# Row-sum adds split by early and late tiles between GpSimd and VectorE, without a merge, in a fused attention and expert kernel

## What was changed

Pool adds tiles 0 to 6, VectorE 7 to 11, the latter four steps behind in batches 0 to 6 and so behind the maxima. The merge of the two sums is gone: `row_sums` makes the sums of both accumulators in four groups of 32 output rows, and VectorE adds the two small results before the reciprocal. Expert splits are dealt 6 2 2 2 2 2 2 6 to the batches instead of 3 each, with three places for the raw weights. The context product stands at step 17 instead of 21, the reciprocals at 10 instead of 11, P*V of one tile at every odd step instead of two at every fourth, and the norm of the first two token tiles in batch 7 instead of 6.

```diff
-NORM_AT = 16
+NORM_AT = 4
+HIGH_AT = [(8, 10, 12, 16, 18, 20)] + [(8, 12)] * 6 + [(4, 6, 8, 10, 12, 14)]
+LOW_AT = [(10, 12, 14, 18, 20, 22)] + [(10, 15)] * 6 + [(6, 8, 10, 12, 14, 16)]
+LOADS = {0: [1], 1: [2, 3], 3: [4], 4: [5], 6: [6, 7]}
-POOL_TILES = [0, 1, 2, 4, 6, 8, 10]
+POOL_TILES = [0, 1, 2, 3, 4, 5, 6]
 DVE_TILES = [t for t in range(KT_N) if t not in POOL_TILES]
-    return (10, 12, 14) if c == 0 else (7, 9, 12) if c < 7 else (6, 8, 10)
-    return (13, 21, 23) if c == 0 else (9, 21, 23) if c < 7 else (9, 12, 14)
...
+            def load_expert(e):
+
+                if e == 1:
+                    sp.wait_ge(q_spread, 6 * 16)
+                if 2 <= e < EXPERTS - 1:
+                    sp.wait_ge(w_lo_ready, W_PARTS * (e - 1))
+                if e == EXPERTS - 1:
+                    sp.wait_ge(w_hi_ready, W_PARTS * 5 + 1)
+                    sp.wait_ge(st_made, STEPS * 4)
+                sp.dma_start(raw_of(e), w_exp[e]).then_inc(in_raw[e % 2], 16)
...
                 sp.wait_ge(sum_saved, b + 1)
-                for j in range(2):
-                    sp.dma_start(sums_thin[64 * j:64 * j + 64, :], sums[64 * j:64 * j + 1, :]).then_inc(sum_thin, 16)
+                for i in range(2):
+                    for j in range(2):
+                        row = 64 * i + 32 * j
+                        sp.dma_start(sums_thin[64 * j:64 * j + 64, i, :], sums[row:row + 1, :]).then_inc(sum_thin, 16)
...
-                    if k == 1 and not first(n, c):
+                    if k == 3 and not first(n, c):
                         save_ctx(n, c - 1)
-                    if c == 6 and k == NORM_AT:
+                    if c == 7 and k == NORM_AT:
                         norm(0)
...
-            def merge(n, c):
-
-                b = 2 * n + c
-                dve.wait_ge(pool_added, POOL_ADDS * (b + 1))
-                dve.wait_ge(dve_added, DVE_ADDS * (b + 1))
-                nc.vector.tensor_tensor(acc_dve[c % 2], acc_dve[c % 2], acc_pool[c % 2], ALU.add).then_inc(sum_merged, 1)
...
             def reciprocals(n, c):
                 b = 2 * n + c
-                dve.wait_ge(sum_thin, 32 * (b + 1))
-                nc.vector.reciprocal(recip_thin[:], sums_thin[:]).then_inc(recip_done, 1)
+                dve.wait_ge(sum_thin, 64 * (b + 1))
+                link(nc.vector.tensor_tensor(sum_whole[:], sums_thin[:, 0, :], sums_thin[:, 1, :], ALU.add))
+                nc.vector.reciprocal(recip_thin[:], sum_whole[:]).then_inc(recip_done, 1)
...
             def body(n, c):
-                for k in range(STEPS + 2):
+                behind = 4 if has_next(n, c) else 2
+                for k in range(STEPS + behind):
                     if has_next(n, c):
                         for i in max_chunks_at(k):
                             reduce_chunk(n, c + 1, i)
-                    if k >= 2 and (k - 2) // 2 in DVE_TILES:
-                        add(n, c, (k - 2) // 2, k % 2)
-                    if k == 11 and not first(n, c):
+                        if k == 19:
+                            maxima(n, c + 1)
+                    if k >= behind and (k - behind) // 2 in DVE_TILES:
+                        add(n, c, (k - behind) // 2, k % 2)
+                    if k == 10 and not first(n, c):
                         reciprocals(n, c - 1)
-                    if k in low_at(c):
-                        w_low(n, c, low_at(c).index(k))
-                    if k == 21 and not first(n, c):
+                    if k in LOW_AT[c]:
+                        w_low(split_at(c, LOW_AT)[k])
+                    if k == 17 and not first(n, c):
                         context(n, c - 1)
...
-                    if k == 19 and has_next(n, c):
-                        maxima(n, c + 1)
-                    if c == 6 and k == 1:
-                        dve.wait_ge(x1_ready, 2)
-                        norm((0, 1))
                     if c == 7:
-                        if k == 6:
+                        if k == 1:
+                            dve.wait_ge(x1_ready, 2)
+                            norm((0, 1))
+                        if k == 8:
                             normalise((0, 1), 1, xn2)
...
-                merge(n, c)
...
-                            last = nc.tensor.matmul(at[j][64:65, lo - HALF * j:hi - HALF * j], mx16[:, r:r + 1],
+                            last = nc.tensor.matmul(at[j][64:128, lo - HALF * j:hi - HALF * j], mx16[:, r:r + 1].to_broadcast([128, 64]),
...
             def row_sums(n, c):
 
                 b = 2 * n + c
-                pe.wait_ge(sum_merged, b + 1)
-                for j in range(2):
-                    last = nc.tensor.matmul(AUX[0][64 * j:64 * j + 64, 0:HALF], ones[0:KP, :], acc_dve[c % 2][:, j, :],
-                                            start=True, stop=True)
+                pe.wait_ge(dve_added, DVE_ADDS * (b + 1))
+                pe.wait_ge(pool_added, POOL_ADDS * (b + 1))
+                for i, acc in enumerate((acc_dve, acc_pool)):
+                    for j in range(2):
+                        at = 64 * i + 32 * j
+                        last = nc.tensor.matmul(AUX[0][at:at + 32, 0:HALF], ones[0:KP, 0:32], acc[c % 2][:, j, :],
+                                                start=True, stop=True)
...
-                    if k == 1 and not first(n, c):
-                        pv(n, c - 1, KT_N - 2)
-                        pv(n, c - 1, KT_N - 1)
-                    if k % 4 == 1 and k >= 5:
+                    if k in (1, 3) and not first(n, c):
+                        pv(n, c - 1, KT_N - 2 + k // 2)
+                    if k % 2 == 1 and k >= 5:
                         pv(n, c, t - 2)
-                        pv(n, c, t - 1)
...
-            row_sums(0, 7)
+            last_sums()
```

More of the change, by code:

```diff
@@ L54 @@
 W_PARTS = 3
+HIGH_AT = [(8, 10, 12, 16, 18, 20)] + [(8, 12)] * 6 + [(4, 6, 8, 10, 12, 14)]
+LOW_AT = [(10, 12, 14, 18, 20, 22)] + [(10, 15)] * 6 + [(6, 8, 10, 12, 14, 16)]
+W_COLS = EW // W_PARTS
+LOADS = {0: [1], 1: [2, 3], 3: [4], 4: [5], 6: [6, 7]}
 FIRST_ORDER = [0, 4, 1, 2, 3, 5, 6]
@@ L70, in max_chunks_at, with split_at @@
     return [c for c in range(CHUNKS) if 3 + c * 17 // CHUNKS == k]
-def high_at(c):
-    return (10, 12, 14) if c == 0 else (7, 9, 12) if c < 7 else (6, 8, 10)
-def low_at(c):
-    return (13, 21, 23) if c == 0 else (9, 21, 23) if c < 7 else (9, 12, 14)
+def split_at(c, steps):
+    return {steps[c][i]: sum(len(steps[b]) for b in range(c)) + i for i in range(len(steps[c]))}
 def fold_on_act(s, p):
@@ L140, in build @@
         stage_q = G[:, 4480:7168].rearrange("p (n b s) -> p n b s", n=PAIRS, b=REST)
-        raw_w = G[:, 8960:8960 + EW]
+        raw_even = G[:, 8960:8960 + EW]
+        raw_odd = W[:, 6144 - EW:6144]
+        raw_last = Q_hi[:, 0:2 * EW].bitcast(F32)
         xn1 = G[0:TP, 9728:10752].rearrange("p (i d) -> p i d", i=TT)
@@ L149, in build @@
         sums = sb("sums", [128, HALF])
-        sums_thin = sb("sums_thin", [128, 7])
+        sums_thin = sb("sums_thin", [128, 2, 7])
+        sum_whole = sb("sum_whole", [128, 7])
         recip_thin = sb("recip_thin", [128, 7])
@@ L207, in out_bank @@
             return AUX[u % 2] if u >= TWO_OUT else AUX[0]
-        in_x, in_wkr, in_wqr, in_kcq, in_vfold, in_kv0, in_kv1, in_kv2, in_kvs, in_cs, in_gate, in_experts = (
-            sem("in_" + n) for n in ("x", "wkr", "wqr", "kcq", "vfold", "kv0", "kv1", "kv2", "kvs", "cs", "gate", "experts"))
+        in_x, in_wkr, in_wqr, in_kcq, in_vfold, in_kv0, in_kv1, in_kv2, in_kvs, in_cs, in_gate = (
+            sem("in_" + n) for n in ("x", "wkr", "wqr", "kcq", "vfold", "kv0", "kv1", "kv2", "kvs", "cs", "gate"))
+        in_raw = [sem(f"in_raw_{name}") for name in ("even", "odd")]
         in_wq = [sem(f"in_wq_{half}") for half in ("first", "second")]
@@ L225, in build @@
             sem(n) for n in ("st_made", "exp_done", "pv_done", "ctx_saved", "dve_added", "pool_added"))
-        sum_merged, w_hi_ready, w_lo_ready, sum_made, sum_saved, sum_thin, recip_done, recip_rowed, recip_wide, last_recip, ctx_ready, proj_made, x1_ready = (
-            sem(n) for n in ("sum_merged", "w_hi_ready", "w_lo_ready", "sum_made", "sum_saved", "sum_thin", "recip_done", "recip_rowed", "recip_wide", "last_recip",
+        w_hi_ready, w_lo_ready, sum_made, sum_saved, sum_thin, recip_done, recip_rowed, recip_wide, last_recip, ctx_ready, proj_made, x1_ready = (
+            sem(n) for n in ("w_hi_ready", "w_lo_ready", "sum_made", "sum_saved", "sum_thin", "recip_done", "recip_rowed", "recip_wide", "last_recip",
                              "ctx_ready", "proj_made", "x1_ready"))
@@ L238, in batches, with raw_of, w_part @@
                 body(0, c)
+        def raw_of(e):
+            return raw_last if e == EXPERTS - 1 else raw_odd if e % 2 else raw_even
+        def w_part(flat, part):
+            return flat[:, part * W_COLS:(part + 1) * W_COLS]
         def first(n, c):
@@ L294, in copy_k @@
```

(58 more changed lines are left out.)

## The program it belongs to

```python
x = x + xattn(layernorm(x), ctx)          # x (8, 56, 256), ctx (8, 1500, 64)
    # q_r = (x Wq^T) w_kc_q W_qr ; k_r = rope(ctx) W_kr
    # attn = softmax(q_r . k_r) ; ctx_c = attn @ rope(ctx)
    # out = (ctx_c w_kc_kv) Wo^T
x = x + moe(layernorm(x))
    # silu(x Ws1) * (x Wsg) Ws2 + sum over top 3 of w_e * (silu(x W1e) * (x Wge)) W2e
```

## Where the time went without the edit

| | |
|---|---|
| time, median of 3 | 351.8 us (351.63 to 352.03) |
| profiled execution | 350.62 us, span 348.5 us |
| TensorE busy | 321.9 us, 92% |
| VectorE busy | 264.5 us, 76% |
| ScalarE busy | 192.0 us, 55% |
| Pool busy | 195.3 us, 56% |
| chain that ended last | TensorE 52%, VectorE 27%, transfers 9%, issue 8% |
| Pool's adds (L415) | 96 of 1289 ns |
| VectorE's adds (L748) | 64 of 1021 ns |
| VectorE's reductions (L722) | 168 of 670 ns |

### Its profile

One profiled execution on the slowest core, in us unless ns is written; L12 is line 12 of the kernel. 1 busy time (PEld: TensorE's weight loads), 2 busy tenths in 40 slices (PEclk: granted clock), 3 DMA queues, 4 the chain that ended last, 5 costly groups with the idle time before them and its releaser, 6 DMA issues.

```text
span 348.5 us, 7243 instructions
## 1 busy us (share of the span) xinstructions
PE 321.9 (92%) x2789; PEld 194.4 (56%) x2789; DVE 264.5 (76%) x462; ACT 192.0 (55%) x383; POOL 195.3 (56%) x161
## 2 busy tenths in 40 slices
PE   6989999999998998999889899888999998999995
PEld 6867554444443444445335354333345477999995
DVE  1466776797998899599799779969974787564864
ACT  2354665756756757457566565735766534345331
POOL 9314959685995995966898696536555500000000
PEclk9999999999999999999999999989999999999999
DMA  8999529934074164234516506331723400000100
GB/s 241 230 307 347 151 63 238 228 53 149 12 24 124 38 22 88 78 14 16 160 6 22 154 6 22 60 105 7 23 92 13 16 2 1 2 1 2 28 2 26
DMA packets 15090, 27.65 MB, mean 79 GB/s; under 512 B 4070, under 2 KB 10662, under 8 KB 14832
## 3 DMA queue, kind: packets, MB, share of 16 engines
q1 hardware_dynamic: 15056, 27.19, 41.3%
HBM read 17.99 MB, written 0.46 MB: 53 GB/s over the span
## 4 chain that ended last, share of the span: by engine, by line
PE 52%; DVE 27%; DMA 9%; issue 8%; SPq 2%; ACT 1%; DVEq 0%; ACTq 0%
DVE mx_part L722 12%; PE bank L1097 11%; PE bank L1200 8%; DVE G L748 6%; PE bank L1071 6%; PE bank L1214 5%; DMA W<-in_wq 5%; PE bank L1230 5%; PE bank L1232 5%; PE bank L1117 4%; DMA recip<-recip_row 3%; DVE G L755 2%; PE bank L1036 2%; PE bank L1106 2%; DVE W L765 1%
## 5 line engine op out<-in xcount | busy, mean ns | idle before, releaser
L415 POOL TENSOR_TENSOR G<-G 125x448 f32<-125x448 f32 x96 | 121.5, 1289 | 58.9 <-ACT G L612 58.7
L612 ACT ACTIVATE G<-bank 125x448 f32<-125x448 f32 x192 | 100.3, 549 | 74.8 <-PE bank L1232 73.4
L722 DVE TENSOR_REDUCE mx_part<-bank 128x1 f32<-128x500 f32 x168 | 105.3, 670 | 28.3 <-PE bank L1071 28.1
L1097 PE MATMUL bank<-G,V 125*64 125x448 f32 x384 | 81.0, 543 | 0.0
L1071 PE MATMUL bank<-K_both,Q_hi 128*64 128x500 f16 (+1 forms) x315 | 61.0, 381 | 13.9 <-DVE mx_part L722 13.5
L1230 PE MATMUL bank<-Q_hi,K_both 128*64 128x448 f16 (+1 forms) x384 | 69.1, 356 | 1.6 <-ACT G L612 0.5
L1232 PE MATMUL bank<-Q_lo,K_hi 128*64 128x448 f16 (+1 forms) x384 | 68.5, 353 | 0.0
L748 DVE TENSOR_TENSOR G<-G 125x448 f32<-125x448 f32 x64 | 64.0, 1021 | 4.5 <-ACT G L612 4.2
L1071 PEld LDWEIGHTS bank<-K_both,Q_hi 128*64 128x64 f16 (+1 forms) x315 | 18.3, 108 | 45.7 <-DVE mx_part L722 38.4
L1097 PEld LDWEIGHTS bank<-G,V 125*64 125x64 f32 x384 | 26.6, 138 | 27.7 <-issue 18.9
L1200 PE MATMUL bank<-kv,W 128*128 128x224 f16 x384 | 39.3, 259 | 0.0
(11 more groups left out here) (118 smaller groups left out, 345.7 us busy)
## 6 DMA issues: line engine op xcount, KB each, us to landing
G<-in_w_exp SPq DMA_DIRECT2D x8, 768.0 KB, 6.2
V<-roped SPq DMA_DIRECT2D x8, 336.0 KB
W<-in_wq SPq DMA_DIRECT2D x4, 512.0 KB, 16.6
W<-in_wo SPq DMA_DIRECT2D x1, 2048.0 KB, 10.4
kv<-in_ctx SPq DMA_DIRECT2D x1, 1680.0 KB
recip<-recip_row SPq DMA_DIRECT2D x14, 112.0 KB, 7.9
W<-in_kcq SPq DMA_DIRECT2D x1, 1536.0 KB, 13.1
K_hi<-K_both SPq DMA_DIRECT2D x8, 187.5 KB, 6.2
```

Of the source, the lines that this page charges most:

```text
L415: nc.gpsimd.tensor_tensor(to, a, Pr[:, (2 * t + j) % RING, :], ALU.add).then_inc(pool_added, 1)
L612: nc.scalar.activation(Pr[:, k % RING, :], ST[k % 3][0:KP, 0:HALF], ACT.Exp, scale=1.0 / QS)\
L722: nc.vector.tensor_reduce(mx_part[:, r, q:q + 1], MX[(c + i) % 2][:, 0:MXC], X_AXIS, ALU.max).then_inc(mx_read, 1)
L1097: last = nc.tensor.matmul(PV[64 * j:64 * j + 64, 0:HALF], V[c % 2][:, t, :], Pr[:, (2 * t + j) % RING, :], start=(t == 0), stop=(t == KT_N ...
```

## Timing with the edit

Run time went up by 10.2%.

The changed kernel took 388.0 us (median of 4, 386.04 to 389.86) beside 351.91 us for the kernel before: a ratio of 1.1016, interval 1.095 to 1.1082.

A forecast was written before the change was run, and what follows sets the result against it. The prediction took TensorE and VectorE, feeding each other in the attention part, as the bound. From 351.8 us it took 2.8 (norm) and 1.1 (last merge) and added 0.6 (steady batches): 348.5 us, range 341 to 356.

The forecast's parts named there:

- the gain set against this wait: Attention batches: work taken off VectorE and P*V in halves let TensorE gain 2 to 2.5 us a batch.
- the price of the move: Context product at step 17: VectorE stands still about 3 us in each of seven batches, 2.5 us of each counted as TensorE's.
- the steady batches: Steady attention batches together: the gain about eaten up by the wait for the reciprocals, net +0.6 us.
- The way to the other side: Step 17: 4 us wait all reaches TensorE, lowers its clock; six batches lose 1.3 us each; about 356 us; slower 0.30.
- Pool keeps its twelve adds and has room for them: Attention batches: Pool's number of adds stays at twelve and Pool has room for them; no time given.
- The norm moved to batch 7: Layer norm leaves the start of batch 6, where TensorE idled 2.84 us; no maxima wait behind it in batch 7: -2.8 us.
- the last merge: The last merge of the two sums, which stood in the chain, goes away: -1.1 us.

## Review

### Why the prediction was wrong

The prediction was 348.5 us, 341 to 356, with 0.63 for faster; the change made the kernel 10% slower, 388.0 instead of 351.9 us.

**The main cause of the slowdown** is the context product at step 17. It stands on VectorE ahead of the last two chunks and the maxima, and its reciprocals come by two steps of small transfers that take some 11 to 12 us together. VectorE stood for them 18.7 us in all. In five batches this reached TensorE, which stood 13.1 us for the maxima behind the product (0.2 us in the whole kernel before) and then worked at the lower clock for some us. With this product alone put back to step 21 the changed kernel took 365.7 us, so its place has 22 of the 36 us; with it alone moved to 17 the old kernel took 380.5 us.

**The step of the prediction that failed is the gain set against this wait.** The prediction took 2.5 us in each of seven batches, 17.5 us, as the price of the move, and let 2 to 2.5 us a batch be gained by the merge that is gone, the missing split, the adds behind the maxima and P*V in halves, so that the steady batches came out at +0.6 us. By these terms the changed kernel without the move should have taken 348.5 - 17.5 = 331.0 us. It took 365.7 us. Of the 39.5 us between prediction and measurement, 34.7 us are there, and 4.8 us in the price of the move (22.3 instead of 17.5 us). The six steady batches, from the row sums at step 5 of one batch to the next, show it (us; TensorE's busy and idle time in them):

| kernel | six batches | busy | idle |
|---|---|---|---|
| before | 173.1 | 159.8 | 13.3 |
| the whole change | 199.3 | 171.0 | 28.3 |
| the change, product back at 21 | 182.2 | 162.2 | 20.0 |
| the same, reciprocals at 13, product at 25 | 176.5 | 160.0 | 16.5 |
| before, product alone at 17 | 200.6 | 167.3 | 33.3 |

The change without the move should have shortened these six batches by 12 to 15 us; it lengthened them by 9.1 us. There was hardly room for the gain: TensorE idled 13.3 us in them before, 2.2 us a batch, so a gain of 2 to 2.5 us a batch asked for all of its idle time to go.

**What came instead of the gain** was in part a new wait. The reciprocals at step 10 wait for the row sums' transfers. In the changed kernel these landed in 4.3 and 4.6 us (medians) in the batches in which two experts' weights had been issued ahead of them on the same queue, in 2.8 and 2.9 us with one, and in 1.9 us with none; that there are four of them instead of two isn't what makes them late, then. VectorE stood for them in three batches, 6.2 us, TensorE paused 3.2 to 3.8 us behind each, and its clock fell behind each pause. With the reciprocals at 13 and the context product at 25 this wait is gone, and the time fell from 365.7 to 360.6 us. VectorE still stood 14.8 us for the reciprocals' way back, but with the maxima ahead of it, and TensorE had no wait for the maxima.

**The price of the move** was named for the right reason: about 3 us of wait on VectorE in each of seven batches, of which measured were 18.7 / 7 = 2.7 us. It came out at 2.8 us a batch in the six steady ones, near the 2.5 us of the sum, but not by the way of the sum, which had it as idle time alone and named the clock only for the other side. Of the 17.0 us that the move costs there (199.3 against 182.2 us), about 8 us are TensorE's idle time and about 9 us are longer busy time at the lower clock. In the batch looked at, a pause of 3.09 us was followed by 6 us at 0.72 of the clock, 1.7 us more. That the size came near is luck in part: too much idle time and no clock. Another 5.1 us of the move's cost lie behind step 5 of batch 7, where the product waited 5.4 us. In the old kernel the move alone cost 27.5 us in the six batches, since VectorE waited longer for each product (4.3 us). The parts don't add up, then, but in neither order does the rest of the change gain: it costs 13.8 us with the product at 21 and 7.5 us with it at 17. The way to the other side had the clock and put its worst case at 356 us, 32 us too low, since it kept the same gain.

**"Pool keeps its twelve adds and has room for them" was right for Pool and left VectorE's splits out.** Pool's seven tiles in a row leave fewer gaps, and VectorE's operations on SBUF took longer beside them: the low parts read from `G` took 1399 ns each instead of 775 ns, and one, put at step 13 of batch 0, took 6.45 us. VectorE's adds, now behind Pool's, gained more than that (617 instead of 1021 ns, 64 of them), so on balance its busy time fell; what hurt was where the slow low parts stood. The reductions, which read PSUM, took 673 ns as before. The splits cost time in batch 0, where the first low part, three steps earlier than before, waited 4.3 us for the query transfers and TensorE paused for 4.13 us. With the product at 21 and the splits of batch 0 later as well, the first low part met Pool instead, and TensorE paused for 5.38 us (368.9 us against 365.7 us without that move, intervals overlapping).

**The norm moved to batch 7** was to save 2.8 us, and the last merge 1.1 us. The batches around the norm's old place bear this out in part: with the other waits mostly gone (the kernel of 360.6 us), batches 5 and 6, from row sums to row sums, took 56.8 us against 59.9 us before. But batch 7 has six splits, the norm, two loads of activation tables on ScalarE (1.28 us each) and the reciprocals in one line, and the rest behind its step 5 stayed 3.1 us longer than before. Which of these has the 3.1 us wasn't shown.

**What stays open:** of the 36 us, 22 are the context product's place and 5 to 7 those of the reciprocals and the context product after it. The last 7 to 9 us (10 us between the two profiled spans) weren't isolated. They lie in batch 0 (3.5 us), in the six batches (3.4 us) and behind step 5 of batch 7 (3.1 us), by the marks of the trace. Whether P*V in halves or the missing merge are worth anything by themselves was not run, nor what the matmuls that turn the maxima into a row cost now that they fill 64 rows instead of one (their weight loads took 109 instead of 84 ns, the matmuls 218 ns as before).

### What to carry to other kernels

Before you let TensorE gain by work taken off another engine, look at how long TensorE is idle in that stage: the gain can hardly be larger than that, here 2.2 us a batch, unless its own work gets shorter too. Ahead of a consumer that waits for a transfer, count the steps from its producer: a move to an earlier step of an in-order engine is safe only if the transfer has landed by then, and everything behind it on that engine inherits the wait. With the product behind the maxima VectorE waited nearly as long for the transfers (14.8 us), and TensorE no longer waited for the maxima. Price a pause of TensorE with the slow stretch behind it, here 1.7 us on top of 3.1 us, and once for each batch in which it recurs. When GpSimd's work is packed without gaps, look at what VectorE reads from SBUF in the same stretch: one kind of operation took 1399 instead of 775 ns here without any change of its own.

### What the runs showed of the hardware

- The reciprocals' way back is two transfers of 1.8 KB each, 1.8 us in the chain, and then two of 112 KB each, 9.3 us. Each of the latter spreads one row to 64 partitions and lands 6.4 to 9.4 us after its issue, with the same median of 7.9 us in both kernels. It isn't the amount of data alone that sets this: expert weights of 768 KB landed in 5.9 us (median).
- In the kernel after, the transfers of the row sums (1.8 KB each) landed in 1.9 us with no expert weights issued ahead of them in the batch, in 2.8 and 2.9 us with one load of 768 KB and in 4.3 and 4.6 us with two. In the kernel before they landed in 1.8 us (median) with one such load ahead, which in the batch looked at had been issued 5.2 us earlier; in batch 4 of the kernel after it was 3.0 us.
- Behind pauses of TensorE of 2.0, 2.0, 2.5, 3.1 and 3.5 us for the maxima the clock fell to the lower level for some us. A pause of 1.8 us at 131.0 us of the same kernel had no lower clock behind it, nor had one of 2.0 us with the product at 21.
- A VectorE instruction with two SBUF inputs took 6.45 instead of 0.68 us beside several GpSimd instructions that followed without a gap, and ended 0.54 us behind the end of Pool's chain. Reductions from PSUM beside the same chain took 0.68 us, as elsewhere (means of 670 and 673 ns).
- Where Pool is idle (175.3 to 184.5 us of the kernel after), an add of 125x448 on VectorE takes 4.36 / 8 = 0.55 us; the mean before was 1.02 us.
- Row sums by four matmuls of 32 output rows each took 0.89 us in the chain and those by two of 64 rows 0.75 us, so the four run nearly at once.
